# A graph kernel with two norms: the sum of a Gram block and its transpose moves off TensorE

## The chip, the cores and the metric

The kernel runs on one core of one Trainium2 chip. The metric is the device time of one execution in microseconds, taken as the median of several runs. The profile is that of one further execution. Engines are named as the profile names them: PE is TensorE (its weight loads are PEld), DVE is VectorE, ACT is ScalarE, POOL is GpSimd, and SP is SyncE, which here only issues DMAs.

## What is computed

x has shape (128, 64, 512): 128 batches of 64 nodes with 512 features. adj is a symmetric 64 x 64 matrix of zeros and ones. All is float32.

```python
def reference(x, adj, bias, W_lang, W_grav, W_V, W_O, gate_logit, log_sigma):
    # first layer: mix the nodes, add x, layer norm
    x = layernorm(x + einsum('bnf,nm->bmf', x, adj * adj) + bias)
    # second layer
    z_l, z_g, v = x @ W_lang.T, x @ W_grav.T, x @ W_V.T
    zn = z_l / maximum(norm(z_l), 1e-8)
    A_l = maximum(zn @ zn.T, 0) * not_eye                       # similarity
    sq = sum(z_g * z_g)
    d2 = maximum(sq + sq.T - 2 * z_g @ z_g.T, 0)
    A_g = exp(-d2 / (2 * sigma ** 2)) * not_eye                 # distance
    K = w_l * row_stochastic(A_l * adj) + (1 - w_l) * row_stochastic(A_g * adj)
    out = (K @ v) @ W_O.T
    return layernorm(x + out)
```

## The kernel before

The 128 batches go in 16 groups of eight. A tile of 128 partitions holds the 64 nodes of two batches, so that a group is four such pairs of 512 features each. Matrix products are done in parts of float16 (a high and a low part of each operand, three products). W_lang and W_grav enter by their Gram matrices: with M = W'W split as L + L' (L block-triangular, the diagonal blocks halved where needed), the program forms P = L h (`project`, `diagonal_blocks`), then T = h' P (`gram`), and needs T + T' in place of h' M h. One bank of PSUM, `ps_t`, holds T of a group: 64 rows for each of two batches, and 512 columns, which are four pairs by two sides (lang and grav) by 64 columns.

For each group g, PE does in this order: `mix` of the next group's first half (the first layer), six projections and the halved diagonal blocks of both sides (lang: `project` 0 to 2, grav: `project` 4 to 6), `mix` of the other half, `kernel_t` and `attend` (K times v) for the group before, `values` 0, `gram`, `values` 1 and 2, the norm of x of the third group on (`third_norm`), `values` 3, `symmetrise`, `spread`. `symmetrise` (L633) makes T + T' on PE: ACT has copied T to `t_sb` (`t_copy`), POOL takes out its diagonal (`t_diagonal`), DVE sums that (`diagonals`), subtracts the distance diagonal from the grav half of `t_sb` (`shifted`) and forms the squared norms (`squared_norms`); then 16 float32 products of 64 x 64 blocks of `t_sb` with the identity add T' to `ps_t`. ACT turns `ps_t` into `e_sb`: `rectify` is a Relu on the lang side, `exponent` four Exp on the grav side, with a bias `exp_bias` that POOL makes (`distance_bias`). `spread` (L644) puts the inverse norms of the columns into PSUM, and DVE multiplies (`similarities`).

In the next group's time DVE makes K of the group before: `gravities`, `row_sums`, `scaled_sums` (`degr`), `clamped_sums` (`degm`), `inverse_sums` (`dinv`), `row_factors` (`cfac`), `scale_rows`, `sum_sides` (`ks_sb`), and after these the low parts `p_low` of the projections. `project` j (j over 4) waits until `p_low` j-4 is done, because it writes the PSUM bank that `p_low` reads.

The output's second layer norm runs beside this: `out_means` (DVE), `o_squares` (ACT), `ln2` (POOL: the inverse root `rstd2`), `out_shift` (DVE: the shift `nmr2`), `normalise` (ACT). The scale of x for the first layer goes `x_squares` (ACT), `x_sum` (DVE), `third_norm` (PE), `x_base` (DVE), `x_scale` and `x_back` (POOL), `x_inverse` (DVE); x is then scaled and split (`x_scaled`, `x_high` on ACT, `x_low` on POOL).

Each engine has an order written by hand, and semaphores tie them. Groups 1 to 12 run in a loop of six rounds of two groups on all engines but SP; groups 0, 13, 14 and 15 are written out. SP issues for each group the transposing DMAs of h (`transposes`), a copy of y into h that the residual needs (`keep_rows`), the copies `turn`, the store of the group before that, and the load of x. `add_bias` of pair 0 (L1066), the first DVE work of a group, waits for the copy `keep_rows` (semaphore `h_kept`) since it overwrites y.

## Time and profile before

| | us |
|---|---|
| median of 3 runs (536.26 to 537.25) | 536.39 |
| the profiled execution | 537.09 |
| its span, first to last instruction | 535.3 |
| PE busy | 522.9 |
| DVE busy | 419.0 |
| ACT busy | 387.5 |
| POOL busy | 252.4 |
| mean granted clock of TensorE | 0.997 of full speed (2.4 GHz) |

The profiled execution took 1.8 us more than its span, and 0.7 us more than the median. One group takes 29.90 us in the middle of the run. A row of a timeline gives the start in us from the start of the span, the duration, engine, line, operation, the tile written and those read, the shape and the count, and in square brackets how long the engine had been idle and what ended that. Successive instructions of one engine overlap a little, so that start-to-start distance is shorter than a duration.

### The profile page before, as it was taken

What the parts mean: (1) busy time and instruction counts of PE and PEld (TensorE: products, weight loads), DVE (VectorE), ACT (ScalarE), POOL (GpSimd) and SP (SyncE); (2) the same over time, 40 slices, a digit from 0 to 9 for tenths busy, and PEclk for the clock granted to TensorE, in tenths of its full rate; (3) what the DMA queues carried; (4) which work ended last, traced back from release to release, by engine and by line L of the source; (5) the groups of instructions that cost most, each with busy time, mean ns of one, the idle gap of its engine ahead of it and who ended that gap; (6) DMA issues with size and microseconds to landing.
All of it is one profiled execution on the core that took longest, in us unless ns stands there. A gap on an engine that the chain in (4) does not pass through costs nothing.

```text
span 535.3 us, 17040 instructions
## 1 busy us (share of the span) xinstructions
PE 522.9 (98%) x6577; PEld 300.3 (56%) x6577; DVE 419.0 (78%) x996; ACT 387.5 (72%) x827; POOL 252.4 (47%) x327
## 2 busy tenths in 40 slices
PE   9999899999999999999999999999999999999994
PEld 7544545556464656556564646556564646555551
DVE  1677669697988969696988969696978979696664
ACT  1679748777887878787888878787878876646463
POOL 0344554556363655556463645456473646424011
PEclk9999999999999999999999999999999999999998
DMA  8994382695756557585746566585756553536204
...
DMA packets 99886, 81.80 MB, mean 153 GB/s; under 512 B 72976, under 2 KB 77328, under 8 KB 97936
## 3 DMA queue, kind: packets, MB, share of 16 engines
...
## 4 chain that ended last, share of the span: by engine, by line
PE 88%; DVE 4%; DMA 3%; SPq 2%; issue 1%; ACT 0%; POOLq 0%; DVEq 0%; POOL 0%; ACTq 0%
PE proj L577 22%; PE proj L531 17%; PE ps_t L598 8%; PE ps_k L577 8%; PE proj L543 7%; PE ps_k L531 5%; PE front L481 4%; PE ps_t L633 3%; PE ps_k L543 2%; PE proj L804 2%; DMA o<-in_L_gnn_W_O 2%; PE ps_t L543 2%; PE front L683 2%; PE ps_v L653 2%; DMA h<-y 1%; PE ps_t L683 1%
## 5 line engine op out<-in xcount | busy, mean ns | idle before, releaser
L1524 POOL TENSOR_TENSOR x_lo<-x_in,x_hi 128x512 f16<-128x512 f32 x60 | 70.4, 1175 | 53.2 <-ACT x_hi L833 53.2
L1529 POOL TENSOR_TENSOR h_lo<-y,h_hi 128x512 f16<-128x512 f32 x60 | 70.7, 1197 | 42.6 <-ACT h_hi L837 42.6
L577 PE MATMUL proj<-m_hi,ht_hi 128*64 128x512 f16 x384 | 73.6, 379 | 0.0
L577 PE MATMUL proj<-m_lo,ht_hi 128*64 128x512 f16 x384 | 73.5, 379 | 0.0
L577 PE MATMUL proj<-m_hi,ht_lo 128*64 128x512 f16 x384 | 73.5, 379 | 0.0
L543 PE MATMUL proj<-ht_turn,l_turn 64*64 64x512 f16 x432 | 70.2, 379 | 0.0
L843 ACT ACTIVATE p_hi<-proj 128x512 f16<-128x512 f32 x96 | 51.5, 595 | 18.4 <-PE proj L543 18.4
L1113 DVE TENSOR_TENSOR p_lo<-proj,p_hi 128x512 f16<-128x512 f32 x96 | 60.1, 681 | 2.2 <-ACT p_hi L843 2.2
L1535 POOL TENSOR_TENSOR ve<-mv,eps_ln 128x2 f32<-128x2 f32 x32 | 7.3, 229 | 110.3 <-DVE mv L1092 110.3
L848 ACT ACTIVATE uv<-proj 128x512 f16<-128x512 f32 x48 | 28.6, 597 | 37.6 <-PE proj L577 36.1
L1103 DVE TENSOR_TENSOR uv<-proj,uv 128x512 f16<-128x512 f32 x48 | 33.1, 690 | 26.4 <-ACT uv L848 26.4
L1066 DVE SCALAR_TENSOR_TENSOR y<-front,xinv,bias_b 128x512 f32<-128x512 f32 x60 | 43.3, 743 | 5.9 <-PE front L481 3.4
L887 ACT ACTIVATE o<-o,nmr,rstd 128x512 f32<-128x512 f32 x60 | 44.2, 821 | 0.0
L598 PE MATMUL ps_t<-p_hi,ht_hi 128*64 128x128 f16 x512 | 43.8, 219 | 0.3 <-DVE o L1186 0.2
L598 PE MATMUL ps_t<-p_hi,ht_lo 128*64 128x128 f16 x512 | 43.8, 219 | 0.0
L598 PE MATMUL ps_t<-p_lo,ht_hi 128*64 128x128 f16 x512 | 43.8, 219 | 0.0
L827 ACT ACTIVATE x_in<-x_in,xscale 128x512 f32<-128x512 f32 x60 | 43.0, 722 | 0.0
L882 ACT ACTIVATE o_square<-o,omean 128x512 bf16<-128x512 f32 x60 | 42.5, 715 | 0.4 <-DVE omean L1194 0.4
L1085 DVE BATCH_NORM_STATS2 stats<-y 128x6 f32<-128x512 f32 x64 | 42.1, 680 | 0.0
L837 ACT ACTIVATE h_hi<-y 128x512 f16<-128x512 f32 x60 | 36.1, 634 | 7.9 <-DVE y L1098 7.7
L822 ACT ACTIVATE x_square<-x_in 128x512 bf16<-128x512 f32 x60 | 37.2, 632 | 2.2 <-DMA x_in<-in_x 1.7
L833 ACT ACTIVATE x_hi<-x_in 128x512 f16<-128x512 f32 x60 | 37.4, 628 | 0.8
...
## 6 DMA issues: line engine op xcount, KB each, us to landing
...
```

What stands on the lines that cost most here:

```text
L531: pe.matmul(unit_bank[j][:, :], a[s][:, blk(k, c), :], b[g.parity][:, k, :], start=(n == 0), stop=False, skip_group_check=True)
L543: return pe.matmul(unit_bank[4 * side + c][cols, :], w, x, start=start, stop=True, skip_group_check=True)
L577: mm = pe.matmul(value_bank[p][q * N:(q + 1) * N, :], a[g.parity][:, k, rows:rows + N], b[:, k, :], start=(n == 0), stop=(n == len(passes) ...
L598: mm = pe.matmul(ps_t[q * N:(q + 1) * N, p * P:(p + 1) * P], t[g.parity][:, c, b * N:(b + 1) * N], a[:, c, b, :, :].rearrange("p s n -> p ...
L827: act.activation(x_in[g.parity][:, p, :], x_in[g.parity][:, p, :], ACT.Copy, scale=xscale[g.parity][:, 0:1]).then_inc(xscaled_ready, 1)
L843: act.activation(p_hi[:, j % 4, :, j // 4, :], by_batch(unit_bank[j]), ACT.Copy).then_inc(phi_ready, 1)
L882: act.activation(o_square[:, p, :], o[:, p, :], ACT.Square, scale=D ** -0.5, bias=omean[:, p:p + 1], accum_out=ovar[:, p:p + 1]).then_inc( ...
L887: act.activation(o[:, p, :], o[:, p, :], ACT.Identity, scale=rstd2[:, p:p + 1], bias=nmr2[:, p:p + 1]).then_inc(out_ready, 1)
L1066: dve.scalar_tensor_tensor(out=y[:, MIXED[p], :], in0=front[p % 2][:, :], scalar=xinv[g.parity][:, 0:1], in1=bias_b[:, :], op0=ALU.mult, o ...
L1113: dve.tensor_tensor(p_lo[:, j % 4, :, j // 4, :], by_batch(unit_bank[j]), p_hi[:, j % 4, :, j // 4, :], ALU.subtract).then_inc(plo_ready, 1)
L1524: pool.tensor_tensor(x_lo[:, p, :], x_in[g.parity][:, p, :], x_hi[:, p, :], ALU.subtract).then_inc(xlo_ready, 1)
L1529: pool.tensor_tensor(h_lo[:, MIXED[n], :], rows[:, MIXED[n], :], h_hi[:, MIXED[n], :], ALU.subtract).then_inc(hlo_ready, 1)
```

## The change

T + T' is made on ACT and DVE. DVE's transposition works on 32 x 32 blocks, so ACT first writes `z_sb`: a copy of `t_sb` (`keep_blocks`), over which four copies of 32 partitions by 256 columns put the two off-diagonal 32 x 32 blocks of each 64 x 64 block in each other's place (`swap_blocks`). DVE transposes `z_sb` into `s_sb` (`turned`) and adds `t_sb` (`symmetric_sums`). `exponent` is then one Exp over 128 x 256 from `s_sb`, without a bias; `similarities` takes the maximum with zero itself, so `rectify`, `distance_bias` and `symmetrise` are gone. POOL makes `nmr2` from an `offset` (the output's mean times a constant), so DVE's `out_shift` is gone, and POOL does `x_scale` and `x_back` ahead of `ln2`. The copy `keep_rows` of group 1 is issued in the middle of that group's transposes. In group 0 `p_low` 4 stands ahead of `row_stats` 3, and `x_sum` stands behind `symmetric_sums`.

```diff
@@ SP: transposes, and the main sequence
                 for n, p in enumerate(MIXED):
+                    if n == 2 and g is groups[1]:
+                        keep_rows(g)
...
-                keep_rows(groups[n + 1])
+                if n > 0:
+                    keep_rows(groups[n + 1])
@@ PE: project, values, iteration
-                            pe.wait_ge(relu_ready, g.prev().count(1, 1))
-                            pe.wait_ge(exp_ready, g.prev().count(1, 1))
+                            pe.wait_ge(t_ready, g.prev().count(1, 1))
...
-                    if summed and n == len(passes) - 1:
-                        symmetrise_waits(g)
+                    if spread_next and n == len(passes) - 1:
+                        spread_waits(g, first)
...
-            def symmetrise(g, first):
...
+            def spread_waits(g, first=False):
+
+                pe.wait_ge(r_ready, g.count(1, 1))
+                if first:
+                    pe.wait_ge(xbase_ready, 2)
+                else:
+                    pe.wait_ge(sum_ready, g.prev().count(4, 4))
...
-                    values(g, 3, summed=True)
-                    symmetrise(g, first)
+                    values(g, 3, first, spread_next=True)
                     spread(g, split, third)
@@ ACT
-                    act.wait_ge(sim_ready, g.prev().count(1, 1))
+                    act.wait_ge(s_ready, g.prev().count(1, 1))
...
+            def keep_blocks(g):
+
+                act.wait_ge(shifted_ready, g.count(1, 1))
+                act.activation(z_sb[:, :], t_sb[:, :], ACT.Copy).then_inc(z_ready, 1)
+
+            def swap_blocks(g):
+
+                act.wait_ge(z_ready, g.count(5, 1))
+                halves = [tile[:, :].rearrange("p (b c j) -> p c b j", b=GB, c=2) for tile in (z_sb, t_sb)]
+                for q in range(2):
+                    for c in range(2):
+                        rows, others = (slice(q * N + i * 32, q * N + i * 32 + 32) for i in (c, 1 - c))
+                        act.activation(halves[0][rows, 1 - c, :, :], halves[1][others, c, :, :], ACT.Copy).then_inc(z_ready, 1)
 
             def exponent(g):
...
+                act.wait_ge(s_ready, g.count(1, 1))
+                act.activation(by_slot(e_sb), of_side(s_sb, 1), ACT.Exp, scale=cexp[:, 0:1]).then_inc(exp_ready, 1)
@@ ACT: opening (group 0)
-                for p in range(PAIRS):
-                    x_squares(third, p)
+                x_squares(third, 0)
+                x_squares(third, 1)
+                keep_blocks(g)
                 u_high(g, 1)
+                swap_blocks(g)
+                x_squares(third, 2)
+                x_squares(third, 3)
                 u_high(g, 2)
                 u_high(g, 3)
-                rectify(g)
                 exponent(g)
@@ DVE
+            def turned(g):
+
+                dve.wait_ge(z_ready, g.count(5, 5))
+                dve.transpose(out=s_sb[:, :], in_=z_sb[:, :]).then_inc(turned_ready, 1)
+
+            def symmetric_sums(g):
+
+                dve.wait_ge(turned_ready, g.count(1, 1))
+                dve.tensor_tensor(s_sb[:, :], s_sb[:, :], t_sb[:, :], ALU.add).then_inc(s_ready, 1)
...
-                dve.wait_ge(relu_ready, g.count(1, 1))
+                dve.wait_ge(s_ready, g.count(1, 1))
                 dve.wait_ge(spread_done, g.count(1, 1))
-                dve.tensor_tensor(of_side(a_sb, 0), of_side(e_sb, 0), by_slot(ps_v), ALU.mult).then_inc(sim_ready, 1)
+                dve.scalar_tensor_tensor(out=of_side(a_sb, 0), in0=of_side(s_sb, 0), scalar=0.0, in1=by_slot(ps_v),
+                                         op0=ALU.max, op1=ALU.mult).then_inc(sim_ready, 1)
@@ DVE: opening (group 0)
+                p_low(g, 4)
                 row_stats(nxt, 3)
                 row_moments(nxt, 1)
-                for j in range(4, 8):
-                    p_low(g, j)
+                p_low(g, 5)
...
                 u_low(g, 1)
+                turned(g)
+                symmetric_sums(g)
+                x_sum(third)
+                u_low(g, 2)
                 x_base(third, x_norm_bank)
+                similarities(g)
+                u_low(g, 3)
                 x_inverse(third)
@@ DVE: the last group
                     diagonals(g)
+                    shifted(g)
                     squared_norms(g)
-                    shifted(g)
                     residual(before, 3, False)
                     out_means(before, 1)
+                    diagonal_matrices(g)
+                    turned(g)
+                    symmetric_sums(g)
                     u_low(g, 0)
@@ POOL
+            def out_offset(g):
+                pool.wait_ge(omean_ready, g.count(2, 2))
+                pool.tensor_tensor(offset[:, :], omean[:, :], root_d[:, :], ALU.mult).then_inc(offset_ready, 1)
...
+                pool.wait_ge(rstd2_ready, g.count(1, 1))
+                pool.wait_ge(offset_ready, 1 + g.count(1, 1))
+                pool.tensor_tensor(nmr2[:, :], offset[:, :], rstd2[:, :], ALU.mult).then_inc(nmr2_ready, 1)
@@ POOL: every group but the first
+                out_offset(before)
                 inverse_norm(g)
-                distance_bias(g, False)
                 norm_factors(g, False)
-                ln2(before)
                 if has_square:
                     x_scale(third)
                     x_back(third)
+                ln2(before)
                 if has_split:
                     x_low(split, 3)
```

How the order moves on each engine is shown at three places of the loop's first group. In each row stand line, operation, the tile written and those read, the shape, and the semaphores that it waits for; REGISTER_ALU and ISA rows set or compare registers.

ACT, from the second value block (`uv` is written by `u_high`) to the exponent, before:

```order
L848 ACTIVATE uv<-proj 128x512 [waits proj_done]
L881 REGISTER_ALU
L882 ACTIVATE o_square,ovar<-o,omean 128x512 [waits omean_ready] x2
L847 REGISTER_ALU
L848 ACTIVATE uv<-proj 128x512 [waits proj_done]
L833 ACTIVATE x_hi<-x_in 128x512 [waits xscaled_ready,l0_done]
L847 REGISTER_ALU
L848 ACTIVATE uv<-proj 128x512 [waits proj_done]
L858 ACTIVATE e_sb<-ps_t 128x4x64 [waits sym_done]
L865 ACTIVATE e_sb<-ps_t,exp_bias,cexp 128x64 [waits exp_bias_ready,sym_done]
L865 ACTIVATE e_sb<-ps_t,exp_bias,cexp 128x64 x3
L887 ACTIVATE o<-o,nmr,rstd 128x512 [waits nmr2_ready] x4
```

and after:

```order
L847 ACTIVATE z_sb<-t_sb 128x512 [waits shifted_ready]
L851 ISA
L856 ACTIVATE z_sb<-t_sb 32x8x32 [waits z_ready]
L856 ACTIVATE z_sb<-t_sb 32x8x32 x3
L835 REGISTER_ALU
L836 ACTIVATE uv<-proj 128x512 [waits proj_done]
L875 REGISTER_ALU
L876 ACTIVATE o_square,ovar<-o,omean 128x512 [waits omean_ready] x2
L835 REGISTER_ALU
L836 ACTIVATE uv<-proj 128x512 [waits proj_done]
L860 ACTIVATE e_sb<-s_sb,cexp 128x256 [waits s_ready]
L821 ACTIVATE x_hi<-x_in 128x512 [waits xscaled_ready,l0_done]
```

The two block steps stand ahead of the third `uv`, the third and fourth `o_square` behind it, and `x_hi` (pair 3) behind the exponent, just ahead of the four `normalise`.

DVE, from the diagonal matrices `r_sb` to the first wait of the next group, before:

```order
L1133 TENSOR_TENSOR r_sb<-eye,rr 128x256 [waits rr_ready]
L1075 ISA
L1076 TENSOR_SCALAR xbase<-front 128x1 [waits xnorm_done]
L1198 SCALAR_TENSOR_TENSOR nmr<-omean,rstd 128x4 [waits rstd2_ready]
L1102 REGISTER_ALU
L1103 TENSOR_TENSOR uv<-proj,uv 128x512 [waits uhi_ready]
L1081 RECIPROCAL xinv<-xback 128x1 [waits xback_ready]
L1103 TENSOR_TENSOR uv<-proj,uv 128x512 [waits uhi_ready]
L1140 TENSOR_TENSOR a_sb<-e_sb,ps_v 128x4x64 [waits spread_done,relu_ready]
L1060 REGISTER_ALU
L1062 ISA [waits xinv_ready]
```

and after:

```order
L1143 TENSOR_TENSOR r_sb<-eye,rr 128x256 [waits rr_ready]
L1074 ISA
L1075 TENSOR_SCALAR xbase<-front 128x1 [waits xnorm_done]
L1133 REGISTER_ALU
L1134 STREAM_TRANSPOSE s_sb<-z_sb 128x512 [waits z_ready]
L1139 TENSOR_TENSOR s_sb<-s_sb,t_sb 128x512 [waits turned_ready]
L1101 REGISTER_ALU
L1102 TENSOR_TENSOR uv<-proj,uv 128x512 [waits uhi_ready]
L1080 RECIPROCAL xinv<-xback 128x1 [waits xback_ready]
L1150 SCALAR_TENSOR_TENSOR a_sb<-s_sb,ps_v 128x4x64 [waits spread_done,s_ready]
L1102 TENSOR_TENSOR uv<-proj,uv 128x512 [waits uhi_ready]
```

The transposition and the sum take the place of `nmr`, and `similarities` (`a_sb`) stands ahead of the fourth `uv`, which is now the last row ahead of the next group.

POOL, from the inverse norms `rr` to the end of the group, before:

```order
L1564 TENSOR_TENSOR rr<-nsq,minus_half 128x4 [waits nsq_ready]
L1569 TENSOR_TENSOR exp_bias<-diag,exp_scale 128x4
L1575 TENSOR_TENSOR rk<-rr,kt_scale 128x8 [waits rr_ready]
L1540 REGISTER_ALU
L1541 TENSOR_TENSOR ve<-ovar,eps_ln 128x4 [waits ovar_ready]
L1543 TENSOR_TENSOR rstd<-ve,minus_half 128x4 [waits ve2_ready]
L1515 ISA
L1516 TENSOR_TENSOR xscale<-xbase,minus_half 128x1 [waits xbase_ready]
L1520 TENSOR_TENSOR xback<-xscale,wscale 128x1 [waits xscale_ready]
L1524 TENSOR_TENSOR x_lo<-x_in,x_hi 128x512 [waits xhi_ready]
```

and after:

```order
L1550 TENSOR_TENSOR offset<-omean,root_d 128x4 [waits omean_ready]
L1580 TENSOR_TENSOR rr<-nsq,minus_half 128x4 [waits nsq_ready]
L1586 TENSOR_TENSOR rk<-rr,kt_scale 128x8 [waits rr_ready]
L1524 ISA
L1525 TENSOR_TENSOR xscale<-xbase,minus_half 128x1 [waits xbase_ready]
L1529 TENSOR_TENSOR xback<-xscale,wscale 128x1 [waits xscale_ready]
L1553 REGISTER_ALU
L1554 TENSOR_TENSOR ve<-ovar,eps_ln 128x4 [waits ovar_ready]
L1556 TENSOR_TENSOR rstd<-ve,minus_half 128x4 [waits ve2_ready]
L1558 REGISTER_ALU [waits rstd2_ready]
L1559 TENSOR_TENSOR nmr<-offset,rstd 128x4 [waits offset_ready]
L1533 TENSOR_TENSOR x_lo<-x_in,x_hi 128x512 [waits xhi_ready]
```

`offset` stands ahead of `rr`, the scale of x ahead of the output's `ve` and `rstd`, and `nmr` is new ahead of `x_lo` (pair 3).

## Rows read from the trace of the kernel before

**Rows 1.** The view of stretches: window, length, busy time by engine, PEclk, DMA.
```profile
254.34:284.24 29.90, 29.90 (x403) 17.29 (x404) 24.96 (x58) 23.81 (x52) 15.99 (x20) 1.00 0.63 162
```
**Rows 2.** Timeline of PE (start, us, engine, line, op, tiles, count), boundary of two groups.
```profile
252.11 1.15 PE L633 MATMUL ps_t<-eye,t_sb 64*64 64x64 f32 x32
...
253.09 0.39 PE L644 MATMUL ps_v<-r_sb,w_spread 64*64 64x256 f32 x2
...
254.27 0.39 PE L531 MATMUL proj<-ht_hi,l_lang_hi 128*128 128x512 f16 x1
```
**Rows 3.** Timeline of PEld (weight loads), ahead of the sixth projection.
```profile
262.82 0.10 PEld L531 LDWEIGHTS proj<-ht_hi,l_grav_hi 128*128 128x128 f16 x1 [0.23 <-DVE p_lo L1113]
```
**Rows 4.** Timeline of ACT, the same boundary.
```profile
250.09 0.62 ACT L833 ACTIVATE x_hi<-x_in 128x512 f16<-128x512 f32 x1
...
252.22 0.60 ACT L848 ACTIVATE uv<-proj 128x512 f16<-128x512 f32 x1 [1.51 <-PE proj L577]
...
253.30 0.38 ACT L858 ACTIVATE e_sb<-ps_t 128x256 f32<-128x256 f32 x1 [0.49 <-PE ps_t L633]
253.58 1.28 ACT L865 ACTIVATE e_sb<-ps_t,exp_bias,cexp 128x64 f32<-128x64 f32 x4
...
254.74 2.93 ACT L887 ACTIVATE o<-o,nmr,rstd 128x512 f32<-128x512 f32 x4
```
**Rows 5.** Timeline of DVE, the same boundary.
```profile
246.40 0.69 DVE L1119 TENSOR_REDUCE diag<-t_diag 128x8 f32<-128x512 f32 x1
...
253.81 0.42 DVE L1140 TENSOR_TENSOR a_sb<-e_sb,ps_v 128x256 f32<-128x256 f32 x1 [0.27 <-PE ps_v L644]
...
254.69 1.41 DVE L1066 SCALAR_TENSOR_TENSOR y<-front,xinv,bias_b 128x512 f32<-128x512 f32 x2 [0.46 <-PE front L481]
...
258.77 0.17 DVE L1157 TENSOR_TENSOR degr<-deg,rr 128x8 f32<-128x8 f32 x1
258.97 0.17 DVE L1161 TENSOR_SCALAR degm<-degr 128x8 f32<-128x8 f32 x1
...
259.42 0.78 DVE L1170 TENSOR_TENSOR cfac<-dinv,rk 128x8 f32<-128x8 f32 x1
...
262.09 1.88 DVE L1113 TENSOR_TENSOR p_lo<-proj,p_hi 128x512 f16<-128x512 f32 x3
```
**Rows 6.** Timeline of POOL, the same boundary.
```profile
258.07 0.71 POOL L1537 TENSOR_TENSOR rstd<-ve,minus_half 128x2 f32<-128x2 f32 x1
...
259.02 1.16 POOL L1524 TENSOR_TENSOR x_lo<-x_in,x_hi 128x512 f16<-128x512 f32 x1 [0.24 <-ACT x_hi L833]
```
**Rows 7.** Timelines of POOL and DVE, second group, where two instructions meet.
```profile
78.83 1.16 POOL L1524 TENSOR_TENSOR x_lo<-x_in,x_hi 128x512 f16<-128x512 f32 x1
...
78.86 1.15 DVE L1157 TENSOR_TENSOR degr<-deg,rr 128x8 f32<-128x8 f32 x1
```
**Rows 8.** Timelines of SP's queue and DVE: the copy of h.
```profile
99.77 0.53 SPq L384 DMA_DIRECT2D h<-y  x1
...
104.96 1.41 DVE L1066 SCALAR_TENSOR_TENSOR y<-front,xinv,bias_b 128x512 f32<-128x512 f32 x2 [0.47 <-DMA h<-y]
...
247.49 0.54 SPq L384 DMA_DIRECT2D h<-y  x1
```
**Rows 9.** Timelines of PE and DVE, groups 0 and 1.
```profile
68.42 0.17 PE L492 MATMUL front<-xsum,ones 128*64 128x1 bf16 x2
...
73.30 0.39 PE L531 MATMUL proj<-ht_hi,l_lang_hi 128*128 128x512 f16 x1
...
83.28 0.39 PE L531 MATMUL proj<-ht_hi,l_grav_hi 128*128 128x512 f16 x1 [0.71 <-DVE p_lo L1113]
...
66.45 0.41 DVE L1128 TENSOR_TENSOR t_sb<-t_sb,diag 128x256 f32<-128x256 f32 x1
```
**Rows 10.** Timelines of POOL and DVE in the last group.
```profile
512.25 1.11 POOL L1564 TENSOR_TENSOR rr<-nsq,minus_half 128x4 f32<-128x4 f32 x1 [22.73 <-DVE nsq L1123]
...
513.21 0.18 DVE L1194 TENSOR_SCALAR omean<-osum 128x2 f32<-128x2 f32 x1
```

94 lines of the change are left out of this document (29 added, 65 removed).

## The prediction

> **What bounds the kernel now.** I read three views in this order. First the busy times of the engines (the table): PE is at work for nearly the whole span, DVE for 78% of it, ACT for 72%. Then a stretch of one group in the loop: PE is busy for all of its 29.90 us, DVE for 24.96, ACT for 23.81, at full clock [rows 1]. So a group costs what PE does in it, and a product taken from PE is time gained, unless PE then waits. Last the timelines around the boundary of two groups, to see how much room each wait has once PE is earlier.
>
> PE has 16 float32 products for T + T' at 252.11, the spread at 253.09, and the next group's first projection at 254.27 [rows 2]. I call that start zero and give times against it. Behind it the room is small at one place. The weight load of `project` 5, at 262.82 or +8.55, had been waiting 0.23 us for `p_low` 0 [rows 3]. `p_lo` starts at +7.82 and the first of three, some 0.68 long, ends at +8.50 [rows 5]. The load takes 0.10, just in time for the product at +8.66, so that PE loses nothing; but whatever DVE is later than this, PE loses one for one. DVE has been at work nearly without a pause since +0.42 (`y`) [rows 5].
>
> **What is removed.** From the start of the products to the spread it is 253.09 - 252.11 = 0.98 us [rows 2], in each of 16 groups: **-15.7 us**, if PE waits nowhere more. The changes of shape ahead of and behind the spread stay. The spread waits for `r_sb`. From the diagonal sum's end at 247.09 [rows 5] there come `shifted` 0.4 (now ahead of the norms), the norms 0.2, `rr` 1.1 [rows 10], `r_sb` 0.4 and the ways between them: near 249.4, and it is needed at 252.1.
>
> **What is added, in a loop group.** On ACT: a copy of 128 x 512, 0.62 us as the `x_hi` of that size, and four of 256 columns, 0.28 start to start as the Relu (253.30 to 253.58) [rows 4], or 1.9 us from the end of `shifted`. The diagonal sum ends at 247.09 [rows 5], `shifted` 0.42 later, the copies near 249.6. On DVE: the transposition, which this trace does not show. The nearest row has one float32 input of 128 x 512, 0.69 us for the diagonal sum [rows 5]. The bounds are half of it, 0.34, and four times, 2.76, should four-byte data go through in four passes; I take 0.69, since it reads and writes as that row reads. The sum of two such tiles I take at another 0.69. They end near 251.1, a `uv` and `xinv` follow, and `similarities` waits for the spread until 252.83 (253.81 less 0.98), as before. So these two are hidden.
>
> The cost is in what follows. `similarities` now has a `uv` of 0.60 behind it, where `y` came next. DVE reaches `y` at 252.83 + 0.34 + 0.60 = 253.77, and zero is now 253.29: `y` at +0.48 instead of +0.42. That alone costs little. But `degr` starts 4.08 behind `y` (258.77 - 254.69) and `degm` 4.28 [rows 5], now at +4.56 and +4.76. POOL's `x_lo` (1.16 us) started at +4.75 before [rows 6], and only `cfac` met it: 0.78 us long, to the end of `x_lo`, where `degr` of the same size took 0.17 [rows 5]. When `x_lo` starts first, `degr` is caught: in group 1 it took 1.15 us beside an `x_lo` that had started 0.03 earlier [rows 7]. So a small DVE instruction can wait for the whole of a POOL instruction, and it matters which one is caught, since those behind it follow one by one.
>
> `x_lo` starts 4.28 behind the first `normalise` (259.02 - 254.74) [rows 4, 6]. That one will start at 252.22 (`uv`) + 0.50 + 0.43 (one Exp: 1.28 for four, so 0.29 start to start for 64 columns, and 192 more at 0.86 ns, by `uv` and Relu, are 0.17: 0.46, or 0.40 without the bias; I take the middle) + 0.52 (`x_hi`) = 253.67 [rows 4], or +0.38 instead of +0.47, because the Relu and three of four Exp are gone. So `x_lo` is due at +4.66, between `degr` and `degm`. `degr` may hold it back to +4.73; it ends at +5.89, `degm` ends there, `dinv` and `cfac` take 0.45 more (by the starts of rows 5): +6.34, where `cfac` ended at +5.93. Everything on DVE up to `p_lo` is 0.41 later, and PE waits about **0.4 us** ahead of `project` 5. If `degr` itself were caught it would be the same within 0.1. `degm` is of another kind than `degr` and `cfac` (one input and a constant), and no row here shows such a one beside POOL at work; I take it to be caught too, and that it goes free is part of rival 1.
>
> The Trainium skill states this as a rule (SBUF — State Buffer, § Who interferes with whom): VectorE and GpSimd share a port pair, and of two contending instructions the second waits for the whole of the first. The trace agrees (0.78 and 1.15 us in place of 0.17). The page counts `tensor_scalar`, which `degm` is, among those that can contend; this trace's rows leave that open. A reader who took each small instruction at 0.17 us would expect the full 0.98 per group, 4.0 us more in all.
>
> **The sum by groups.** Groups 4 to 13, ten of them, pay 0.4: **+4.0**. Groups 14 and 15 have no `x_lo` to meet and pay nothing there.
>
> In groups 2 and 3 `y` waits for the copy of h. For group 2 it was issued at 99.77, and `y` started at 104.96, 5.2 later, having waited for it [rows 8]. With a group 0.98 shorter, and that copy hung on the h of the same group, `y` stands about 0.9 later against zero, at +1.4. `degr` is then caught for sure: 4.08 behind `y` it starts, takes 1.15, and `degm`, `dinv` and `cfac` need 0.65, so `cfac` ends 5.88 behind `y`, +7.3 instead of +5.93, or 1.36 each: **+2.7**. In the middle of the run the copy is issued at 247.49 [rows 8] and is there 5.2 later, at 252.7, ahead of the new `y` at 253.77.
>
> Group 0: `x_sum` now stands behind the transposition, and the last two squares of x behind the block copies. `t_sb` is shifted at 66.86 [rows 9]; ACT's copy 0.6, a `uv` 0.5, four block copies 1.2, two squares with their reads 1.4 bring it to 70.7, so that `third_norm` starts near 70.9 instead of 68.42 [rows 9], and `values` 3 behind it: PE is 2.5 late. (`p_low` 4 put ahead is of no use then.) In return, from the zero of group 1, 73.30, to `project` 5 it was 9.98 [rows 9] where a loop group has 8.66; with the copy of h issued earlier, only a caught `degr` [rows 7] is left of these 1.3, some 0.6. 2.5 - 0.7 = **+1.8**.
>
> Last group: POOL's `rr` now stands behind `offset`, which waits for the second `omean`. That is done at 513.39, and `rr` started at 512.25 [rows 10]: 1.3 later. `r_sb` then ends near 515.2, 0.6 behind the place that the products leave free: **+0.6**.
>
> -15.7 + 4.0 + 2.7 + 1.8 + 0.6 = **-6.6 us**: 530.5 against the profiled execution's 537.09. The runs' median lies 0.7 below that, so I predict **529.8**.
>
> **Rivals.**
>
> 1. No meeting. If the block copies take 0.1 longer each, the third `uv`, the squares and the output's root come later, `normalise` starts at +0.5 or later and `x_lo` at +4.8, behind `degm`: as before, only `cfac` is caught and `p_lo` is in time. The same comes out if `degm` goes free. For it: the margin is 0.1 us, and the price of a copy between partitions is not in this trace. Against: the sum above. It takes off the 4.0: 525.8. If the opening costs nothing either, 524.
>
> 2. A slower transposition. Up to 1.8 us it is hidden (249.7 + 1.8 + 0.6 + 0.6 + 0.1 = 252.8, where `similarities` waits anyway). Beyond, each us puts `y` of every group 1 us later. At four times 0.69, `y` is at +1.44 and 1.4 us are lost in each of 12 groups, 16.6 in place of 6.7, and 0.4 in group 14: +3.7 on the balance, or 540. It decides from 2.5 us on. For it: four-byte data. Against: the 0.69 of the nearest row.
>
> The Trainium skill says of the transposition that it sustains one element per cycle and lane (Vector Engine (DVE) Microarchitecture Reference, § 3.8, The reshape front-end and per-opcode configuration). No row here shows it; by that the price would be about the 0.69 that I took.
>
> 3. More waits of the same kind: the sum of `s_sb` and `t_sb` reads two SBUF tiles and could meet POOL's `xscale`, the copy of h could gate more than two groups, or the opening loses 4. Each gives back 1 to 3 us: 531 to 535.
>
> 4. The change doesn't do what it says: PE waits for the spread where it computed before. Against it: `r_sb` is done 2.7 us ahead of its use. 536.4.
>
> **Chances and range.** My forecast with its own range of 528.3 to 531.3: 0.48. Rival 1: 0.27. Rival 3: 0.15. Rival 2: 0.06. Rival 4: 0.04. The range takes in rival 1 and most of 3: **524.5 to 533.0**. What this measurement can tell from no change is about 0.2%, 1.1 us. Faster 0.91, same 0.03, slower 0.06.
>
> **What the changed profile would show.** The spread 0.1 us behind `values` 3 in the loop. `y` at +0.5 against the first projection. `degm` near 1.1 us long, `cfac` 0.17, and a wait of PE of 0.3 to 0.5 for `p_lo` at `project` 5: right. `degm` at 0.17 and `cfac` still the long one with no wait of PE: rival 1. A transposition over 1.8 us: rival 2. In group 0, PE waiting about 3 us for `xsum` ahead of `third_norm`; in groups 2 and 3, `y` waiting for the copy of h and PE over 1 us for `p_lo`. What would make it wrong: a wait of more than 0.5 us in each group at any other place.

## The result, and the profile of the changed kernel

| | before | changed |
|---|---|---|
| median, us | 536.45 | 530.98 |
| runs, us | 536.26 to 537.25 (4) | 529.03 to 532.49 (4) |
| profiled execution, us | 537.09 | 529.03 |
| its span, us | 535.3 | 527.2 |
| PE / DVE / ACT / POOL busy, us | 522.9 / 419.0 / 387.5 / 252.4 | 508.5 / 434.7 / 408.3 / 256.1 |

The ratio is 0.9884 (0.9857 to 0.991), so the change makes the kernel 1.2% faster. The forecast was 529.8 with a range of 524.5 to 533.0, and the median lies in it, 1.2 us above the forecast. Of all runs here one, of e4, was in a slower state (536.32 us) and is left out of its ratio.

First a group of the loop, whose zero (its first projection) stands at 251.13; it answers to [rows 1].

The view of stretches of the changed kernel: window, length, busy time by engine, PEclk, DMA.

```profile
251.13:280.12 28.99, 28.99 (x372) 16.20 (x371) 25.98 (x60) 25.13 (x53) 16.23 (x22) 1.00 0.65 167
```

The group takes 28.99 instead of 29.90, and PE is busy for all of it. So 0.91 of the 0.98 of the 16 products is gained (0.92 in the mean of groups 4 to 13), and DVE's and ACT's 1.0 and 1.3 us more cost nothing here. The timelines of its boundary answer to [rows 2 to 6]; each fence below is one engine.

PE and PEld:

```profile
249.91 0.43 PE L634 MATMUL ps_v<-r_sb,w_spread 64*64 64x256 f32 x2
...
251.13 0.39 PE L535 MATMUL proj<-ht_hi,l_lang_hi 128*128 128x512 f16 x1
...
259.80 0.10 PEld L535 LDWEIGHTS proj<-ht_hi,l_grav_hi 128*128 128x128 f16 x1 [0.34 <-DVE p_lo L1112]
```

ACT:

```profile
245.37 0.63 ACT L847 ACTIVATE z_sb<-t_sb 128x512 f32<-128x512 f32 x1
246.03 1.73 ACT L856 ACTIVATE z_sb<-t_sb 32x256 f32<-32x256 f32 x4
247.79 0.60 ACT L836 ACTIVATE uv<-proj 128x512 f16<-128x512 f32 x1
...
250.51 0.50 ACT L860 ACTIVATE e_sb<-s_sb,cexp 128x256 f32<-128x256 f32 x1
250.91 0.62 ACT L821 ACTIVATE x_hi<-x_in 128x512 f16<-128x512 f32 x1
251.71 2.93 ACT L881 ACTIVATE o<-o,nmr,rstd 128x512 f32<-128x512 f32 x4 [0.18 <-POOL nmr L1559]
```

DVE:

```profile
247.80 0.71 DVE L1134 STREAM_TRANSPOSE s_sb<-z_sb 128x512 f32<-128x512 f32 x1 [0.20 <-ACT z_sb L856]
248.55 0.69 DVE L1139 TENSOR_TENSOR s_sb<-s_sb,t_sb 128x512 f32<-128x512 f32 x1
...
250.68 0.42 DVE L1150 SCALAR_TENSOR_TENSOR a_sb<-s_sb,ps_v 128x256 f32<-128x256 f32 x1 [0.77 <-PE ps_v L634]
...
251.62 1.40 DVE L1065 SCALAR_TENSOR_TENSOR y<-front,xinv,bias_b 128x512 f32<-128x512 f32 x2
...
255.89 0.17 DVE L1172 TENSOR_SCALAR degm<-degr 128x8 f32<-128x8 f32 x1
...
256.33 0.83 DVE L1181 TENSOR_TENSOR cfac<-dinv,rk 128x8 f32<-128x8 f32 x1
```

POOL, the same boundary; then POOL and DVE one group later, whose zero is 280.12:

```profile
250.29 1.02 POOL L1556 TENSOR_TENSOR rstd<-ve,minus_half 128x4 f32<-128x4 f32 x1
251.47 0.20 POOL L1559 TENSOR_TENSOR nmr<-offset,rstd 128x4 f32<-128x4 f32 x1 [0.16 <-POOL rstd L1556]
...
255.99 1.16 POOL L1533 TENSOR_TENSOR x_lo<-x_in,x_hi 128x512 f16<-128x512 f32 x1 [0.30 <-ACT x_hi L821]
...
284.90 1.16 POOL L1533 TENSOR_TENSOR x_lo<-x_in,x_hi 128x512 f16<-128x512 f32 x1 [0.23 <-ACT x_hi L821]
...
284.87 0.17 DVE L1172 TENSOR_SCALAR degm<-degr 128x8 f32<-128x8 f32 x1
```

What the reader is to see: the transposition takes 0.71 and ends long before `similarities`, which waits 0.77 for the spread. `y` stands at +0.49 and `degm` at +4.76, as worked out. But `x_lo` starts at +4.86 here and at +4.78 one group later, where +4.66 was predicted: 0.10 and 0.03 us behind `degm`. So `degm` goes free, only `cfac` is held up, to +6.03, and `p_lo` comes in time for the sixth projection, as before. The ACT and POOL rows show the way there: the four block copies took 1.73 instead of 1.2 us, and behind them stand the squares, `rstd` and the new `nmr` of POOL, for which `normalise` waited 0.18. Without that wait `normalise` would have started at +0.40, where +0.38 was forecast. One group later `nmr` ends at +0.46 and `normalise` starts at +0.49.

The view of PE's waits tells where it was idle:

```profile
PE front L497 <- DVE xsum L1071: 3.3, 1, 3.3
PE proj L535 <- DVE p_lo L1112: 2.9, 4, 1.5
...
PE ps_k L581 <- DVE p_lo L1112: 1.0, 1, 1.0
PE ps_v L634 <- DVE r_sb L1143: 0.4, 1, 0.4
PE proj L535 <- DMA ht_turn<-ht_lo: 0.2, 1, 0.2
```

Three of these places lie in timelines. Group 0, group 14 (SP's queue, DVE, PE), and the last group:

```profile
71.31 0.19 PE L497 MATMUL front<-xsum,ones 128*64 128x1 bf16 x2 [3.27 <-DVE xsum L1071]
...
442.82 2.58 SPq L380 DMA_TRANSPOSE ht_hi<-h_hi  x1
...
449.48 0.55 SPq L388 DMA_DIRECT2D h<-y  x1
...
456.00 1.41 DVE L1065 SCALAR_TENSOR_TENSOR y<-front,xinv,bias_b 128x512 f32<-128x512 f32 x2 [1.43 <-DMA h<-y]
...
464.36 0.39 PE L535 MATMUL proj<-ht_hi,l_grav_hi 128*128 128x512 f16 x1 [1.52 <-DVE p_lo L1112]
...
506.78 0.65 PE L634 MATMUL ps_v<-r_sb,w_spread 64*64 64x256 f32 x4 [0.44 <-DVE r_sb L1143]
...
520.15 0.75 DVE L1282 SCALAR_TENSOR_TENSOR o<-h,ku_unit,proj 128x512 f32<-128x512 f32 x1 [0.61 <-DMA out<-o]
```

In group 0 PE waits 3.27 us for the sum of x. In group 14 one transposing DMA took 2.58 us to issue where most take 1.2 to 1.3, the copy of h left at -4.5 instead of the loop's -5.7, and `y` waited 1.43 for it. The late issue does not explain this alone, since the time from the issue to `y` changes too: in that group `y` stood at +2.0 with the copy issued at -4.5 here, at +2.3 with an issue at -5.4 (e7), and at +0.75 with an issue at -4.2 (e10). In the last group PE waits 0.23 for the turned copy of h and 0.44 for `r_sb`, and the last residual waits 0.61 for a store.

The span divides into stretches that can be compared from kernel to kernel. G is the first product of group 0's Gram step. Ahead of it lie setup and the first part of group 0. The setup, up to the zero of group 0, differs by 3 us between executions (42.00 to 45.00), whatever the kernel. From that zero to G it is 17.70 in the kernel before and in e8 and 16.97 or 16.98 in all others. G comes 0.7 us sooner there with `p_low` 4 put ahead: PE waits 1.0 us instead of 1.9 for it ahead of `values` 0. Times in us, from the PE timelines of one execution each:

| execution | G | G to third_norm | G to zero of group 1 | groups 1-3 | 4-13 | 14 | 15 to end |
|---|---|---|---|---|---|---|---|
| before | 60.56 | 7.86 | 12.74 | 91.28 | 298.95 | 29.22 | 42.55 |
| changed | 60.00 | 11.31 | 15.28 | 88.95 | 289.77 | 30.00 | 43.20 |
| e1, changed again | 60.42 | 11.30 | 16.71 | 90.12 | 289.74 | 30.26 | 43.25 |
| e2, early copy | 59.23 | 11.30 | 15.27 | 89.41 | 290.21 | 28.39 | 42.29 |
| e3, opening | 59.94 | 7.86 | 11.84 | 90.08 | 289.77 | 28.77 | 42.80 |
| e4, late degr | 59.83 | 11.30 | 15.27 | 90.02 | 289.81 | 29.98 | 43.29 |
| e5, order of PE | 59.64 | 11.30 | 13.78 | 89.20 | 289.75 | 28.92 | 43.11 |
| e6, joined | 59.31 | 7.85 | 11.83 | 90.31 | 289.78 | 28.57 | 43.40 |
| e7, two transposes | 58.97 | 12.03 | 18.72 | 88.20 | 289.76 | 30.33 | 42.82 |
| e8, no products | 61.55 | 7.86 | 11.81 | 90.85 | 292.20 | 30.02 | 42.07 |
| e9, late y | 60.17 | 11.31 | 16.91 | 88.67 | 293.38 | 30.66 | 43.41 |
| e10, fill | 61.97 | 11.31 | 15.28 | 88.49 | 289.77 | 28.29 | 42.70 |
| e11, best | 60.47 | 11.30 | 13.36 | 89.15 | 289.77 | 28.42 | 43.53 |
| e12, sum ahead | 60.39 | 10.45 | 13.33 | 89.28 | 289.77 | 28.43 | 43.30 |

Take 0.98 a group off the row of before, and the first two rows give what came back: from G to the zero of group 1 15.28 - 11.76 = 3.5, groups 1 to 3 0.6, groups 4 to 13 0.6, group 14 1.8, the rest 1.6. Ahead of G it is -0.6 (setup +0.2, group 0 -0.7, rounding aside), so that group 0 as a whole, from its zero to that of group 1, came out at +2.8. Together -15.7 + 8.1 - 0.6 = -8.1, the difference of the spans (rounding aside).

### The profile page after: what moved, and what is told of

It reads as the page before. It is cut to its first block, busy times and chain, and to the rows that moved or that the text cites. A ratio compares the mean times of both kernels' runs of the same rounds, so it can differ in the third digit from the quotient of the medians.

```text
span 527.2 us, 16064 instructions
## 1 busy us (share of the span) xinstructions
PE 508.5 (96%) x6065; PEld 283.0 (54%) x6065; DVE 434.7 (82%) x1012; ACT 408.3 (77%) x843; POOL 256.1 (49%) x342
## 4 chain that ended last, share of the span: by engine, by line
PE 66%; DVE 12%; DMA 8%; ACT 5%; SPq 4%; issue 2%; POOL 2%; DVEq 0%; POOLq 0%; ACTq 0%
PE proj L581 16%; PE proj L535 12%; PE ps_t L602 6%; PE ps_k L581 6%; PE proj L547 5%; PE ps_k L535 4%; PE front L486 3%; DVE p_lo L1112 3%; DMA h<-y 2%; SPq L380 2%; PE ps_k L547 2%; DMA o<-in_L_gnn_W_O 2%; PE proj L792 2%; DMA x_in<-in_x 2%; DVE stats L1084 2%
## 5 line engine op out<-in xcount | busy, mean ns | idle before, releaser
L535 PE MATMUL proj<-ht_hi,l_lang_lo 128*128 128x512 f16 x96 | 36.4, 379 | 0.2 <-DMA ht_turn<-ht_lo 0.2
L535 PE MATMUL proj<-ht_hi,l_lang_hi 128*128 128x512 f16 x96 | 36.6, 381 | 0.0
```

The costliest lines, as they stand in the source:

```text
L535: pe.matmul(unit_bank[j][:, :], a[s][:, blk(k, c), :], b[g.parity][:, k, :], start=(n == 0), stop=False, skip_group_check=True)
```

## The experiments

Each ratio is to runs of the kernel before on the same chip, whose median lay between 536.56 and 537.73.

**The same kernel again.** Its first four runs differed by 3.5 us.

> The changed kernel once more, unaltered, for its scatter (529.0 to 532.5 us so far, where the kernel before had 536.3 to 537.3) and for a second profile. Theory: the scatter comes from the copy of y into h. Its landing moves by a us or more from run to run, and groups 2, 3 and 14 and the last residual now hang on it or on a store. Then the second profile differs from the first in those groups alone (first one: y of group 14 at +2.00 against the first projection, of groups 2 and 3 at +0.9), and the groups from 4 to 13 are 28.97 each again. Rival: it comes from the margin of 0.02 us between degm and POOL's x_lo in the loop; then some of groups 4 to 13 show a long degm and last 29.3 or more, and a run in which all even ones are caught takes 2 us more.

Measured: 530.78 (527.98 to 533.19), ratio 0.9881 (0.9839 to 0.9923), beside a before of 536.56 (534.55 to 540.17). The loop's groups are 28.97 again (289.74 for ten), so the margin at `degm` holds. Groups 2, 3 and 14 do differ: `y` of group 3 stood at +2.03 behind the copy of h (+0.94 in the first execution). But the largest new difference was in neither theory: from G to the zero of group 1 it took 16.71 instead of 15.28. Stretches from third_norm to the spread, of this execution, of the first one, and (ahead of it) PE's idle stretch here:

```profile
68.50:71.70 3.20, 0.00 (x0) 0.00 (x0) 2.49 (x5) 3.10 (x9) 1.49 (x2) 0.93 0.55 119
71.72:75.90 4.18, 4.18 (x27) 1.74 (x27) 0.76 (x2) 0.23 (x1) 2.97 (x4) 0.65 0.42 109
```

```profile
71.31:74.06 2.75, 2.75 (x27) 1.31 (x27) 0.76 (x2) 0.24 (x1) 1.57 (x3) 1.00 0.42 120
```

The same 27 products of `values` 3 take 4.18 us at a mean granted clock of 0.65 (0.50, the lower level, up to 74.7, then 1.00) and 2.75 at 1.00. PE had been idle just before in both, for 3.25 and 3.27 us. That made a third theory: the idle stretch in group 0 also costs clock, in some executions.

**Two transpositions.**

```diff
                 dve.transpose(out=s_sb[:, :], in_=z_sb[:, :]).then_inc(turned_ready, 1)
+                dve.wait_ge(turned_ready, g.count(2, 1))
+                dve.transpose(out=s_sb[:, :], in_=z_sb[:, :]).then_inc(turned_ready, 1)
...
-                dve.wait_ge(turned_ready, g.count(1, 1))
+                dve.wait_ge(turned_ready, g.count(2, 2))
```

> DVE transposes z_sb twice, so each group has 0.7 us more on DVE ahead of the sum. It tests the slack that my second rival gave: hidden up to 1.8 us, so 0.7 more (1.4 in all) costs nothing in the loop. Theory: groups of the loop stay at 28.97, y at +0.5, the time within 0.5 us of the changed kernel's; in group 0, where DVE has less slack, up to 0.7. Rival (the slack is smaller, since the four copies took 1.73 and not 1.2 us, and the sum ends 0.5 later): y some 0.2 later, degm caught by x_lo, 29.3 or more per group and 5 us in all.

Measured: 532.60 (530.62 to 536.55), ratio 0.9929 (0.9907 to 0.9951). The loop is untouched (289.76), so DVE does have 0.7 us to spare there. The median is 1.8 us above e1's, more than the 0.7 that the theory allowed for group 0. In the profiled execution, the fastest of its runs, it is group 0 that is longer: 18.72 from G to the zero of group 1 instead of 15.28, and 2.6 of these 3.4 us are `values` 3 at the lower clock. PE idle, then `values` 3 (stretches):

```profile
67.02:71.00 3.98, 0.00 (x1) 0.00 (x0) 3.26 (x7) 3.38 (x9) 1.49 (x2) 0.85 0.65 156
71.00:76.32 5.32, 5.32 (x26) 2.08 (x27) 0.61 (x2) 0.00 (x0) 2.96 (x4) 0.50 0.17 39
```

With 3.98 us of idle PE the clock is at its lower level (0.50 of full speed, 1.2 GHz) for the whole of `values` 3, 5.32 us instead of 2.75. The mean clock of its runs was 0.985 to 0.993, that of the changed kernel's runs in e1 0.991 to 0.996.

**PE kept at work while it waits.**

```diff
             def third_norm(g, third, first):
 
-                pe.wait_ge(xsum_ready, third.prev().count(1, 1))
                 if first:
                     pe.wait_ge(xbase_ready, 2)
                     pe.wait_ge(y_ready, g.next().count(4, 3))
+                    for _ in range(14):
+                        pe.matmul(front[0][:, 0:P], ones[:, :], ones[:, :], start=True, stop=True)
+                pe.wait_ge(xsum_ready, third.prev().count(1, 1))
-                else:
+                if not first:
```

> In group 0 PE does 14 small float32 products that nobody reads while it waits for the sum of x ahead of third_norm; nothing else is changed. Theory (idle PE there brings the granted clock down in some runs, and values 3 then takes 5.3 instead of 2.7 us): the first projection of group 1 stands where it stood in the better profiled execution (3.97 us behind third_norm), the granted clock is 1.00 there in every execution, and the median lies 1 to 2 us below the changed kernel's 530.8 with its slowest runs gone. Rival (the scatter and the median come from elsewhere): 530.5 to 531, scatter as before.

Measured: 528.55 (527.12 to 530.65), ratio 0.9848 (0.9814 to 0.9882). The useless products (first line) keep the clock at 1.00, and `values` 3 takes 2.77:

```profile
69.95:73.28 3.33, 3.33 (x31) 3.21 (x30) 2.51 (x5) 3.23 (x9) 1.55 (x3) 1.00 0.44 65
73.28:76.05 2.77, 2.77 (x31) 1.33 (x30) 0.76 (x2) 0.23 (x1) 1.59 (x3) 1.00 0.82 210
```

All its runs had a mean clock of 0.994 or more. The median is 2.2 us below that of e1, though the two intervals overlap. The one profile proves little by itself, since the clock also held in three of the five executions without the filling; of the changed kernel's ten runs, however, four had a mean clock below 0.994. So that the filling is what took the slower runs away is likely and not shown. Of the five profiled executions with 3.25 to 3.27 us of idle PE there (changed, e1, e2, e4, e9), the clock fell in e1 and e9 (G to zero 16.71 and 16.91) and in the other three not (15.27 or 15.28). The Trainium skill (TensorE: Matmul & The Clock Gate, § What's actually happening) says that the lower clock is the default state and activity releases it; the traces agree, with 0.50 behind idle PE and 1.00 where the gap was filled.

**The opening.** Two ways to be rid of the idle stretch: the old order of ACT and DVE, or another order of PE.

```diff
@@ e3: ACT, and DVE
                 x_squares(third, 1)
+                x_squares(third, 2)
+                x_squares(third, 3)
                 keep_blocks(g)
                 u_high(g, 1)
                 swap_blocks(g)
-                x_squares(third, 2)
-                x_squares(third, 3)
...
                 squared_norms(g)
+                x_sum(third)
                 u_low(g, 0)
                 diagonal_matrices(g)
                 u_low(g, 1)
+                x_base(third, x_norm_bank)
                 turned(g)
                 symmetric_sums(g)
-                x_sum(third)
                 u_low(g, 2)
-                x_base(third, x_norm_bank)
```

> In group 0 all four squares of x stand ahead of the copy of the blocks again, and the sum of x ahead of the transposition. Theory (my term of +2.5 for group 0): third_norm is back near 68.4 from 71.3, and values 3 and the spread follow; in return the transposition ends near 72 and y of group 1 stands at +1.6 instead of +0.56, so that some 1 us is lost at its sixth projection. 1.5 to 2 us less than the changed kernel. Rival (the block copies and the transposition gate the start of group 1 anyway, by similarities): first projection of group 1 stays near 75.3, no gain.

```diff
@@ e5: PE
+                    if first:
+                        values(g, 3)
+                        third_norm(g, third, first)
+                        spread_waits(g, first)
+                    else:
+                        if has_square:
+                            third_norm(g, third, first)
+                        values(g, 3, first, spread_next=True)
```

> In group 0 PE does values 3 ahead of third_norm, so that the 2.6 us of values 3 fill the 3.3 us in which PE was idle for the sum of x. Theory (that idle stretch costs 2.6 us in every run, and in some runs the granted clock falls behind it, as it fell to 0.50 in one of the two profiled executions of the changed kernel, for 1.4 us more): first projection of group 1 some 1.5 to 2.6 us sooner, the idle time ahead of third_norm under 1 us, the granted clock 1.00 behind it, and a median 2 to 4 us below the changed kernel's 530.8, with less scatter. Rival (DVE, with the transposition, the sum and similarities, sets the start of group 1): 1 us or less gained, the wait moves to the sixth projection of group 1.

Measured: e3 526.81 (524.98 to 530.96), ratio 0.9826 (0.9783 to 0.9868); e5 528.19 (526.26 to 530.27), ratio 0.9845 (0.9819 to 0.9871). In e3 third_norm is back at G + 7.86 and the zero of group 1 comes 3.44 sooner than in the changed kernel; 1.1 of it goes again in groups 1 to 3, where `y` stands at +1.81 and PE waits 1.48 for `p_lo`, a little more than the expected +1.6 and 1. Part of this `y` is a meeting of the kind that rival 3 of the prediction named. DVE's sum of `s_sb` and `t_sb` started 0.10 us behind an `x_lo` of POOL and took 1.61 us instead of 0.69; timelines of DVE and POOL in e3:

```profile
70.46 1.61 DVE L1139 TENSOR_TENSOR s_sb<-s_sb,t_sb 128x512 f32<-128x512 f32 x1
...
70.36 2.72 POOL L1533 TENSOR_TENSOR x_lo<-x_in,x_hi 128x512 f16<-128x512 f32 x2
```

In e5 the wait ahead of third_norm is 0.66 and the zero comes 1.5 sooner. So group 0's order cost 2.3 us where the clock held and more where it fell. The median of e3 lies 4.0 us below e1's, twice what was expected; in the profiled execution 1.2 us more came from group 14 (28.77 instead of 30.00), which this edit does not touch.

**The copy of h.**

```diff
-                    if n == 2 and g is groups[1]:
+                    if n == 2 and g is not groups[0]:
                         keep_rows(g)
...
-                if n > 0:
-                    keep_rows(groups[n + 1])
```

> The copy of y into h is issued in the middle of the transposes in every group, not in group 1 alone, so that it leaves some 5 us sooner and the transposes behind it 0.6 later. Theory (the copy's landing costs groups 2, 3 and 14, and makes the scatter): y of those groups at +0.5, no wait of PE ahead of the sixth projection there; 0.8 + 0.8 + 1.4 = 3.0 us less than the changed kernel, near 526 to 528, and a scatter near 1 us. Rival (the time sits elsewhere, or the later transposes take it back): within 0.5 us of the changed kernel, scatter as before, and a wait of PE for the turned parts of h.

Measured: 531.86 (526.61 to 532.98), ratio 0.9898 (0.9855 to 0.9942): no gain in the median. In the profiled execution, its fastest, `y` of groups 2, 3 and 14 stood at -0.14, +0.02 and +0.02 and group 14 took 28.39 instead of 30.00. But groups 2 and 3 waited for `ht_turn` and `ht_lo` instead, since the transposing DMAs behind the copy left later, and by more than the expected 0.6: in groups 2, 3 and 6 the last of them was issued 3.4 to 4.0 us later against the group's zero (-2.7 instead of -6.6 in group 2), two or three of them taking 1.9 to 2.3 us each to issue. So the copy's landing did cost group 14 its 1.6; the four profiles with the early copy have 28.39 to 28.57 there, the nine other profiles of shorter groups 28.29 (e10, where it landed in time) to 30.66. Issuing it early everywhere trades one wait for another. Why its other runs lie 1 to 6 us above the profiled one stays open, since no profile shows them; the two fastest had a mean clock of 0.995, the four others 0.991 to 0.993.

**The meeting of `degm` and `x_lo`.** First two small instructions ahead of `degr`, then the same two ahead of `y`:

```diff
             def scaled_sums(g):
+                dve.tensor_scalar(hold[:, :], stats1[:, 0, 0:1], 1.0, None, ALU.mult)
+                dve.tensor_scalar(hold2[:, :], stats1[:, 0, 0:1], 1.0, None, ALU.mult)
```

> Two small instructions more on DVE (a constant product of one column, into tiles that nobody reads) ahead of degr in every group, which put degr and degm some 0.14 later: degm near +4.89, where POOL's x_lo starts at +4.77 or +4.86. It tests whether such an instruction with one input and a constant is caught. Theory of the prediction (it is): degm about 1 us long in most of groups 4 to 13, cfac 0.17, PE waits 0.3 to 0.5 ahead of the sixth projection, and the time is 3.5 to 5 us above the changed kernel's. Rival (it goes free): degm 0.17, cfac the long one as in the changed kernel, ending where x_lo ends, and the time within 0.5 us of the changed kernel's.

Measured: 531.57 (528.21 to 536.32), ratio 0.9898 (0.9861 to 0.9934), the loop 289.81. It tells nothing of the loop: `degr` waits for the reduction ahead of it anyway, the two ran in that gap, and `degm` stayed at +4.75. So I moved them.

```diff
                     similarities(g)
                     u_low(g, 3)
+                    dve.tensor_scalar(hold[:, :], stats1[:, 0, 0:1], 1.0, None, ALU.mult)
+                    dve.tensor_scalar(hold2[:, :], stats1[:, 0, 0:1], 1.0, None, ALU.mult)
```

> The two small DVE instructions (0.07 us each from start to start) now stand at the end of every group with a next one, behind the fourth uv, where DVE runs without a pause; so y, degr and degm of the loop's groups stand 0.14 later: degm at +4.89, and POOL's x_lo starts at +4.77 or +4.86. Theory of the prediction (degm is caught and that costs 0.4): degm 1.0 to 1.1 us long and cfac 0.17 in groups 4 to 13, PE waits ahead of the sixth projection, 29.3 to 29.4 a group instead of 28.97, 3.5 to 4.5 us in all over the changed kernel: 534 to 535. Rival (only the 0.14 counts): 29.1 a group, 1.5 us in all.

Measured: 534.83 (532.71 to 539.22), ratio 0.9972 (0.9946 to 0.9997); groups 4 to 13 took 293.38 instead of 289.77. Timelines of DVE, POOL and PE in the group whose zero is 283.26:

```profile
287.94 0.17 DVE L1169 TENSOR_TENSOR degr<-deg,rr 128x8 f32<-128x8 f32 x1
288.14 1.07 DVE L1173 TENSOR_SCALAR degm<-degr 128x8 f32<-128x8 f32 x1
...
289.48 0.17 DVE L1182 TENSOR_TENSOR cfac<-dinv,rk 128x8 f32<-128x8 f32 x1
...
288.03 1.16 POOL L1536 TENSOR_TENSOR x_lo<-x_in,x_hi 128x512 f16<-128x512 f32 x1
...
292.28 0.39 PE L536 MATMUL proj<-ht_hi,l_grav_hi 128*128 128x512 f16 x1 [0.20 <-DVE p_lo L1113]
```

`degm` starts 0.11 behind `x_lo`, takes 1.07 and ends with it. In every other group it starts only 0.02 behind and takes 1.16. Each group lasts 29.34 or 29.42, which is the price that the prediction named (0.4). Where `x_lo` started 0.03 behind `degm` (group 13), `degm` took 0.17 and the group 29.01. Two instructions of 0.07 us cost the loop 3.6 us (293.38 - 289.77) and the kernel 4.1 us between the medians (534.83 - 530.78); by the ratios that is three quarters of the gain. The Trainium skill (SBUF — State Buffer, § Who interferes with whom) counts `tensor_scalar` among the instructions that can contend with GpSimd; the trace agrees, with 1.07 in place of 0.17.

**The removal alone.** The kernel before, without its products and with nothing in their place, so that T stands where T + T' is wanted:

```diff
                         for q in range(2):
-                            half, at = slice(q * N, (q + 1) * N), p * P + side * N
-                            mm = pe.matmul(ps_t[half, at:at + N], t_sb[half, at:at + N], eye2[half, :],
-                                           start=False, stop=True, skip_group_check=True)
-                mm.then_inc(sym_done, 1)
+                pe.sem_inc(sym_done, 1)
```

> The kernel before without its 16 products per group, and with nothing in their place (so T stands where T + T' is wanted). It measures what the removal alone gives. Theory: 16 x 0.98 = 15.7 less, minus what the shorter groups run into by themselves, the landing of the copy of h in groups 2, 3 and 14 (1 to 3.5 us): 522 to 524.5. If it lies there, what ACT and DVE have to do more in the changed kernel costs nothing in the loop, and only its opening and its last group do. Rival (the added work is what costs in the changed kernel): 520.9 and no wait for the copy.

Measured: 527.69 (526.10 to 530.33), ratio 0.9826 (0.98 to 0.9851). Both theories miss: only 9.2 of 15.7 us are gained, and 3.05 of the rest are lost in groups 4 to 13, 29.22 each. Stretch of one group, then DVE, POOL and PEld in it (zero 251.86):

```profile
251.86:281.07 29.21, 29.13 (x372) 16.19 (x370) 24.96 (x59) 23.69 (x53) 16.02 (x20) 1.00 0.66 167
```

```profile
257.23 0.89 DVE L1166 TENSOR_TENSOR cfac<-dinv,rk 128x8 f32<-128x8 f32 x1
...
256.95 1.16 POOL L1520 TENSOR_TENSOR x_lo<-x_in,x_hi 128x512 f16<-128x512 f32 x1 [0.34 <-ACT x_hi L829]
...
260.75 0.10 PEld L531 LDWEIGHTS proj<-ht_hi,l_grav_hi 128*128 128x128 f16 x1 [0.57 <-DVE p_lo L1109]
```

The Relu and four Exp stand behind the last `uv`, and a shorter group puts them later against its zero: `normalise` at +0.80, `x_lo` at +5.09, and `cfac` is held until +6.26. So the rest of the change pays in the loop: with one Exp in place of five instructions `normalise` starts at +0.49 to +0.58, and the 0.24 of each group are saved. Its copy of h costs group 14 the same 1.8 (`y` at +2.03), and groups 1 to 3 give back 2.5. That wait comes from the shorter group and not from the new steps.

**Put together.** e6 is e3 with the early copy in group 14 alone and `offset` behind the inverse norms in the last group:

```diff
@@ e6: SP
-                    if n == 2 and g is groups[1]:
+                    if n == 2 and g in (groups[1], groups[14]):
...
-                if n > 0:
+                if n not in (0, 13):
                     keep_rows(groups[n + 1])
@@ e6: POOL
-                out_offset(before)
+                if has_next:
+                    out_offset(before)
                 inverse_norm(g)
+                if not has_next:
+                    out_offset(before)
```

> Three edits on the changed kernel: the opening's old order of squares and sum of x, the early copy of y into h in group 14 alone, and in the last group offset behind the inverse norms. Theory: the opening gives 3.9 (as measured, 526.8), the copy in group 14 0.4 to 1.2 (there the wait of y for the copy was 1.0 to 1.7), offset 0.4 (the wait of PE for r_sb): 525.0 to 526. y of group 14 at +0.5 or sooner, no wait of PE for r_sb. Rival (these waits are covered by others, as the store of group 14 that the last residual waits for): no further gain, 526.8.

Measured: 526.12 (525.0 to 527.72), ratio 0.9806 (0.9788 to 0.9823). `y` of group 14 stood at +0.48. PE no longer waits for `r_sb` in the last group, but 0.31 for `ks_sb` a little later, the last residual still waits 0.53 for a store, and the wait for the turned copy of h is 0.59 instead of 0.23. The last stretch is no shorter (43.40): of the 0.44 most was covered, as the rival said.

e11 is e5 with that copy and the third square of x ahead of `keep_blocks`; e12 adds the fourth square, and the sum of x ahead of the transposition:

```diff
@@ e12 against e11: ACT, and DVE
+                x_squares(third, 3)
                 keep_blocks(g)
                 u_high(g, 1)
                 swap_blocks(g)
-                x_squares(third, 3)
...
                 u_low(g, 1)
+                x_sum(third)
                 turned(g)
                 symmetric_sums(g)
-                x_sum(third)
```

> Three edits on the changed kernel: values 3 ahead of third_norm in group 0, the third square of x ahead of the copy of the blocks (where ACT waited 1.08 us for DVE), and the early copy of y into h in group 14. Theory: the 0.66 us of waiting for the sum of x that the new order of PE had left go too, and y of group 1 stays at +0.55, where the opening's old order had it at +1.8 and PE waited 1.5 us for p_lo. So it lies 1.5 to 2.5 us under that order's 528.2 and at or under the 526.1 of the joined version: 525.5 to 526.5. Rival (the start is set by the transposition either way, or the square is later than its slot and puts the block copies off): 527 to 528.

> The best version so far (values 3 ahead of third_norm, early copy of y in group 14, 524.9) with all four squares of x ahead of the copy of the blocks, and the sum of x ahead of the transposition. It tells what still held third_norm back by 0.66 us there. Theory (the sum of x stood behind the transposition and the sum of the blocks on DVE): no wait ahead of third_norm, which starts some 10.7 us behind the Gram products' first instead of 11.3; the block copies come 0.2 later, which costs nothing, and the first projection of group 1 stands 0.4 to 0.6 sooner: 524.2 to 524.6. Rival (the transposition's end, by similarities and y, holds group 1): y of group 1 at +1 or more, and the 0.6 is lost again at the sixth projection.

Measured: e11 524.85 (523.9 to 526.5), ratio 0.9772 (0.9744 to 0.9801), the fastest of all; e12 525.76 (524.79 to 526.35) beside a slower before, ratio 0.9772 (0.9744 to 0.98), the same. In e11 the wait ahead of third_norm is still 0.66, so the square was not what held it. The square did bring the zero of group 1 forward by 0.42 against e5 (13.36 and 13.78): DVE no longer waits 0.32 for ACT's `uv`, and `x_base` stands 0.42 sooner. In e12 that wait is gone, and third_norm stands 0.85 sooner, but the zero of group 1 does not move (13.36 and 13.33): the spread behind it waits for `x_base` (0.92 us in e12), which stands behind the transposition, the sum and a `uv` on DVE in both. Neither theory had that.

## Why the prediction was right, and where it was not

The total was right in part by luck: the parts behind the removal were off by up to 3.4 us, and the errors went against each other.

- **The removal, -15.7: held.** The spread follows `values` 3 in the loop, and a group of 28.97 that has no new wait shows 0.92 to 0.93 of 0.98.
- **The new steps: held, but for one price.** Transposition 0.71 for 0.69, sum 0.69, keep copy 0.63 for 0.62. The four block copies were mis-sized: I took 0.28 each from a copy of 128 partitions by 256 columns, they are 0.44. Both were hidden; e7 shows that 0.7 more on DVE is hidden too. `y` +0.49 for +0.48, `degm` +4.76 for +4.76.
- **Groups 4 to 13, +4.0: failed, they paid 0.6.** The step is `normalise` at +0.38 and so `x_lo` at +4.66. I followed only ACT to it; in the changed kernel POOL's `nmr` ended last, behind squares that the 0.5 us of longer block copies had put off. `x_lo` came 0.03 to 0.10 behind `degm`. That the longer copies put `nmr` off is worked out from the rows; no run shortened them. Where the 0.6 (0.06 a group) went is not traced. This was rival 1, with the cause that it named (block copies at least 0.1 longer each), and I gave it 0.27. The mechanism and its price are right: e9 made the meeting happen, and it cost 0.37 to 0.45 a group. The prediction had left open whether a `tensor_scalar` can be caught; e9 shows that it can.
- **Group 0, +2.5: held, +2.8 measured** from zero to zero. third_norm stood 28.29 behind the group's zero, where the forecast 70.9 is 28.04. The 3.5 from G is this and the 0.7 by which `p_low` 4 brought G forward; I had called that of no use, and here it was, since PE only waited longer. In e3, where PE does not wait for the sum of x, the 0.7 is kept: group 0 took 28.81 there, 0.65 less than the 30.44 of before less 0.98. In some executions the group cost 1.4 more, by the clock. That PE's idle time has this second price was in none of my cases.
- **Groups 1 to 3, -0.7 and +2.7, together +2.0: over-sized, 0.6 measured** in the first execution, 1.8 in the second. `y` waited for the copy in groups 2 and 3 as said, and the caught `degr` took 1.15, but `y` stood at +0.9 and not +1.4; how late it is changes with each execution.
- **Group 14, nothing: failed, 1.8.** I took it to need nothing since it has no `x_lo` to meet. The copy of h gates it as it does group 2; rival 3 had "more than two groups".
- **The last group, +0.6: 1.6 measured.** `r_sb` 0.44 was the term; the others are the turned copy of h, which landed late and put PE 0.4 back ahead of the group's Gram step, and the store that the last residual waits for, 0.61, where the kernel before had no such wait.

So the total came near because, of the 4.8 us that groups 1 to 13 did not pay, 3.3 were paid elsewhere: group 14 (1.8), the end (1.0), group 0 (0.3) and the setup (0.2). By the sum of the steps the profiled execution should have been 530.5. It was 529.03, the fastest of its four runs, and the one of e1, with the clock's fall and two later copies, 532.32. The median lies nearer to the forecast than the profiled execution's steps do.
